# A top-2 mixture of experts whose row tiles are taken in pairs, with the first weights stationary on TensorE

**Profile.** One profiled execution on the slowest core, in us unless ns is written; L12 is line 12 of the kernel. 1 busy time (PEld: TensorE's weight loads), 2 busy tenths in 40 slices (PEclk: granted clock), 3 DMA queues, 4 the chain that ended last, 5 costly groups with the idle time before them and its releaser, 6 DMA issues. The chain is left out here.

```text
span 2439.5 us, 48023 instructions
## 1 busy us (share of the span) xinstructions
PE 2103.6 (86%) x14540; PEld 1787.6 (73%) x14541; DVE 1400.0 (57%) x2766; ACT 867.6 (36%) x1753; POOL 729.4 (30%) x586
## 2 busy tenths in 40 slices
PE   3058862699999999999999999999988897799898
PEld 2054562598989988989988989989876664689754
DVE  8976775355565554565654655655656765453222
ACT  1023443233333333333333333333334452353232
POOL 6001103205314523523442352254106010226222
PEclk9578985799999999999999999999999998799999
DMA  2005442113213312322222232232223000005232
GB/s 78 1 2 169 116 157 94 47 36 85 68 51 85 83 53 68 86 58 72 74 75 62 66 84 62 61 86 73 73 68 114 1 2 1 5 16 192 98 114 81
DMA packets 168703, 171.86 MB, mean 70 GB/s; under 512 B 74909, under 2 KB 151557, under 8 KB 167069
## 3 DMA queue, kind: packets, MB, share of 16 engines
q1 hardware_dynamic: 89820, 115.17, 15.0%
q0 software_dynamic: 78656, 53.66, 9.2%
HBM read 93.64 MB, written 75.65 MB: 69 GB/s over the span
## 5 line engine op out<-in xcount | busy, mean ns | idle before, releaser
L1469 DVE TENSOR_TENSOR mo_g_lo<-mo_ps,mo_g_hi 128x512 fp32r<-128x512 f32 x384 | 265.6, 692 | 370.1 <-ACT mo_g_hi L1279 368.1
L1198 PE MATMUL mo_ps<-mo_w_hi,mo_g_hi 128*128 x1536 | 465.1, 303 | 7.5 <-DVE mo_y L1477 7.4
L1106 POOL DMA_INDIRECT mx_sorted<-h,mo_place x192 | 259.8, 1353 | 594.9 <-issue 478.9
L1198 PE MATMUL mo_ps<-mo_w_lo,mo_g_hi 128*128 x1536 | 433.2, 282 | 0.0
L1198 PE MATMUL mo_ps<-mo_w_hi,mo_g_lo 128*128 x1536 | 433.0, 282 | 0.0
L1274 ACT ACTIVATE mo_g<-mo_g 128x512 f32<-128x512 f32 x384 | 242.8, 632 | 533.7 <-DVE mo_g L1464 528.3
L1464 DVE TENSOR_TENSOR mo_g<-mo_ps,mo_b 128x512 f32<-128x512 f32 x384 | 265.0, 690 | 212.5 <-PE mo_ps L1180 199.3
L1118 POOL DMA_INDIRECT mo_y_rows<-my_sorted,mo_place x168 | 231.0, 1375 | 367.7 <-issue 286.2
L1180 PE MATMUL mo_ps<-mo_w_hi,mo_x_hi 128*128 x768 | 306.3, 399 | 7.4 <-issue 6.4
L1180 PE MATMUL mo_ps<-mo_w_hi,mo_x_lo 128*128 x768 | 305.2, 397 | 0.0
L1180 PE MATMUL mo_ps<-mo_w_lo,mo_x_hi 128*128 x768 | 301.9, 393 | 0.0
(11 more groups left out here) (397 smaller groups left out, 3272.9 us busy)
## 6 DMA issues: line engine op xcount, KB each, us to landing
mo_x<-mx_sorted SPq DMA_DIRECT2D x192, 128.0 KB
my_sorted<-mo_y SPq DMA_DIRECT2D x192, 128.0 KB
mo_w_lo<-in_mo_w_dram SPq DMA_DIRECT2D x4, 2048.0 KB, 18.9
mx_sorted<-la_zeros SPq DMA_DIRECT2D x2, 3072.0 KB, 15.1
x_sorted<-la_zeros SPq DMA_DIRECT2D x1, 4626.0 KB, 36.9
ex_x<-x_sorted SPq DMA_DIRECT2D x36, 128.5 KB, 2.1
h_sorted<-la_zeros SPq DMA_DIRECT2D x1, 4608.0 KB, 39.5
ex_h_rows<-h_sorted SPq DMA_DIRECT2D x36, 128.0 KB, 2.0
```

The source lines that it names most:

```text
L1106: gp.indirect_dma_start(x_sorted[grp], bass.IndirectOffsetOnAxis(ap=place[:, grp, k, t:t + 1].bitcast(U32), axis=0), row_of(grp, t), None) ...
L1198: mm = pe.matmul(ps[:, Y, 256 * s:256 * s + D], gs[:, hf, 128 * f:128 * f + 128], w2[part][:, ds(e, 1), HF * hf + f, :].rearrange("p o d - ...
L1469: v.tensor_tensor(g_lo[:, hf, :], ps[:, TURN + hf, :], g_hi[:, hf, :].bitcast(F32), ALU.subtract).then_inc(lo_ok, 1)
```

**Timings so far.**

- time, median of 3 runs: 2443.45 us (2439.33 to 2443.98)
- the profiled execution's time: 2441.32 us
- its span: 2439.5 us
- PE busy: 2103.6 us (86%)
- DVE busy: 1400.0 us (57%)
- ACT busy: 867.6 us (36%)
- POOL busy: 729.4 us (30%)
- mean granted clock of TensorE: 0.936

**Reference program.**

```python
for r in range(4):
    flat = cur.reshape(-1, 256)
    logits = flat @ Wg[r] + bg[r]
    vals, idx = jax.lax.top_k(logits, 2)
    w = jax.nn.softmax(vals, axis=-1)
    cw = jnp.sum(jax.nn.one_hot(idx, 4) * w[..., None], axis=1)
    hmid = jax.nn.gelu(jnp.einsum('nh,ehf->enf', flat, W1) + b1[:, None, :])   # W1: 4 x 256 x 1024
    y = jnp.einsum('enf,efh->enh', hmid, W2) + b2[:, None, :]                  # W2: 4 x 1024 x 256
    cur = cur + jnp.einsum('ne,enh->nh', cw, y)
```

**Modification.** With NW = 24 and four experts the first 10 units of a phase are pairs of windows of one expert, and the last four are single windows; a unit is worked in four pieces of 256 hidden columns. The placement calculation puts each expert's pairs first and its remaining windows behind all pairs.

In a pair the first weights are the stationary operand and the turned x of both windows (256 columns) the moving one, so that the product comes out with the hidden columns on partitions. The expert's weights are copied ahead of that for each piece into a buffer with a fixed address: ScalarE copies the high parts, VectorE the low parts. There is no transpose of g; the bias is per partition and is added in ScalarE's gelu. A single window keeps x as the stationary operand: its raw product is copied by VectorE, turned by TensorE, and the gelu with its bias comes behind that. The turning of x has one PSUM bank instead of halves of it in turn, and y three banks. The gating of the other group moves to quarter slots.

```diff
+PAIRED = (NW - EXPERTS) // 2
+UNITS = PAIRED + NW - 2 * PAIRED
+PIECES, PW = 4, FF // 4
...
-        ROWS_AT = 4
+        ROWS_AT = 8
         TURN_AT = ROWS_AT + 1
-        CHOOSE_AT, PLACE_AT = TURN_AT + GB, TURN_AT + GB + 2
-        HF, HALF = FT // 2, FF // 2
+        CHOOSE_AT = TURN_AT + 2 * GB
...
         w_hi = sb("w_hi", [128, W1N + W2N], F32R)
-        x = sb("x", [WIN, 2, D])
-        x_hi, x_lo = sb("x_hi", [128, 2, KC, WIN], F32R), sb("x_lo", [128, 2, KC, WIN], F32R)
-        g = sb("g", [WIN, 2, HALF])
-        g_hi, g_lo = sb("g_hi", [128, 2, HALF], F32R), sb("g_lo", [128, 2, HALF], F32R)
-        y = sb("y", [WIN, 2, D])
-        b1 = sb("b1", [WIN, EXPERTS, FF])
-        b2 = sb("b2", [WIN, EXPERTS, D])
+        x = sb("x", [WIN, 2, 2, D])
+        x_part = sb("x_part", [128, 2, 2, KC, PAIR], F32R)
+        g = sb("g", [128, 2, PIECE_F * PAIR])
+        g_hi, g_lo = sb("g_hi", [128, 2, PIECE_F * PAIR], F32R), sb("g_lo", [128, 2, PIECE_F * PAIR], F32R)
+        y = sb("y", [WIN, 2, 2, D])
+        b1, b2 = sb("b1", [128, EXPERTS, FT]), sb("b2", [WIN, EXPERTS, D])
...
+        def y_bank(u, v):
+
+            return Y + (2 * min(u, PAIRED) + max(u - PAIRED, 0) + v) % Y_BANKS
+
+        def piece_of(part, p, e):
+            return w1[part][:, ds(e, 1), :, PW * p:PW * p + PW].rearrange("p o k f -> p (o k) f")
...
+            def turn_x(u, s, q, loads):
                 pe.wait_ge(x_loaded[s], loads * 16)
                 pe.wait_ge(x_lo_ok, q + 2)
-                for k in range(KC):
-                    mm = pe.transpose(ps[:, XT, 256 * s + WIN * k:256 * s + WIN * k + WIN], x[:, s, 128 * k:128 * k + 128], ident[:])
+                for v in range(windows_of(u)):
+                    for k in range(KC):
+                        at = PAIR * k + WIN * v
+                        mm = pe.transpose(ps[:, XT, at:at + WIN], x[:, s, v, 128 * k:128 * k + 128], ident[:])
                 mm.then_inc(x_turned, 1)
...
-            def hidden(s, hf, q, e):
-                if hf == 0:
+                return pe.value_load(unit_expert[0:1, n:n + 1], min_val=0, max_val=EXPERTS - 1)
+
+            def hidden(u, p, ph, e):
+                q, s = ph * UNITS + u, u % 2
+                n = q * PIECES + p
+                if p == 0:
                     pe.wait_ge(x_lo_ok, q + 3)
-                pe.wait_ge(biased, q * 2 + hf + 1)
-                at = HALF * hf
-                for a in range(KC):
-                    for part, xs in ((0, x_hi), (0, x_lo), (1, x_hi)):
-                        mm = pe.matmul(ps[:, HID + hf, :], xs[:, s, a, :],
-                                       w1[part][:, ds(e, 1), a, at:at + HALF].rearrange("p o f -> p (o f)"),
-                                       start=(a == 0 and part == 0 and xs is x_hi), stop=(a == KC - 1 and part == 1))
+                pe.wait_ge(gelu_ok, n + 1)
+                if u < PAIRED:
+                    for part_staged in (hi_staged, lo_staged):
+                        pe.wait_ge(part_staged, ph * PIECES * PAIRED + PIECES * u + p + 1)
+                    for c in range(PIECE_F):
+                        for a in range(KC):
+                            for part, xs in ((0, 0), (0, 1), (1, 0)):
+                                mm = pe.matmul(ps[:, HID + p % 2, PAIR * c:PAIR * c + PAIR], staged[:, p % 2, part, a, 128 * c:128 * c + 128],
+                                               x_part[:, s, xs, a, :], start=(a == 0 and part == 0 and xs == 0),
+                                               stop=(a == KC - 1 and part == 1))
+                else:
+                    for a in range(KC):
+                        for part, xs in ((0, 0), (0, 1), (1, 0)):
+                            mm = pe.matmul(ps[:, HID + p % 2, 0:PW], x_part[:, s, xs, a, 0:WIN],
+                                           w1[part][:, ds(e, 1), a, PW * p:PW * p + PW].rearrange("p o f -> p (o f)"),
+                                           start=(a == 0 and part == 0 and xs == 0), stop=(a == KC - 1 and part == 1))
                 mm.then_inc(hid_mult, 1)
 
-            def turn_g(hf, n):
-                pe.wait_ge(gelu_ok, n + 1)
-                pe.wait_ge(lo_ok, n + 1)
-                for f in range(HF):
-                    mm = pe.transpose(ps[:, TURN + hf, 128 * f:128 * f + 128], g[:, hf, 128 * f:128 * f + 128], ident[:])
-                mm.then_inc(g_turned, 1)
-
-            def down(s, hf, q, e):
-                if hf == 0:
-                    pe.wait_ge(y_ok, q + 2)
-                pe.wait_ge(lo_ok, q * 2 + hf + 3)
-                for f in range(HF):
-                    for part, gs in ((0, g_hi), (0, g_lo), (1, g_hi)):
-                        mm = pe.matmul(ps[:, Y, 256 * s:256 * s + D], gs[:, hf, 128 * f:128 * f + 128],
-                                       w2[part][:, ds(e, 1), HF * hf + f, :].rearrange("p o d -> p (o d)"),
-                                       start=(hf == 0 and f == 0 and part == 0 and gs is g_hi),
-                                       stop=(hf == 1 and f == HF - 1 and part == 1))
+            def turn_raw(u, p, ph):
+                pe.wait_ge(raw_ok, raw_count(u, p, ph))
+                for c in range(PIECE_F):
+                    mm = pe.transpose(ps[:, HID + p % 2, PW + 128 * c:PW + 128 * c + 128], g[:, p % 2, PW + 128 * c:PW + 128 * c + 128], ident[:])
+                mm.then_inc(raw_turned, 1)
+
+            def down(u, p, q, e):
+                n = q * PIECES + p
+                pe.wait_ge(lo_ok, n + 3)
+                for v in range(windows_of(u)):
+                    if p == 0:
+                        pe.wait_ge(y_ok, q + 1 + v)
+                    for c in range(PIECE_F):
+                        at = WIN * (windows_of(u) * c + v)
+                        for part, gs in ((0, g_hi), (0, g_lo), (1, g_hi)):
+                            mm = pe.matmul(ps[:, y_bank(u, v), 0:D], gs[:, p % 2, at:at + WIN],
+                                           w2[part][:, ds(e, 1), PIECE_F * p + c, :].rearrange("p o d -> p (o d)"),
+                                           start=(p == 0 and c == 0 and part == 0 and gs is g_hi),
+                                           stop=(p == PIECES - 1 and c == PIECE_F - 1 and part == 1))
                 mm.then_inc(y_mult, 1)
...
+                    q, s = ph * UNITS + u, u % 2
+                    for p in range(PIECES):
+                        slot = PIECES * u + p
+                        b = slot - TURN_AT
+                        gating = rnd is not None and 0 <= b < 2 * GB
+                        hidden(u, p, ph, e)
+                        if p == 0 and u == 0 and not is_at(q, 0):
+                            e_before = expert(entry_of(grp, 0) - 1)
+                        if p == 0 and u + 1 < UNITS:
+                            turn_x(u + 1, 1 - s, q + 1, ph * (UNITS // 2) + (u + 1) // 2 + 1)
+                        elif p == 0 and not is_last(ph):
+                            turn_x(0, 1 - s, q + 1, ph * (UNITS // 2) + UNITS // 2 + 1)
+                        if gating and b % 2 == 0:
+                            turn_rows(ex, other, b // 2)
+                        if gating and b % 2 == 1:
+                            logits(ex, b // 2, rnd)
+                        if rnd is not None and slot == COUNT_AT_SLOT:
+                            count(ex)
+                        if p >= 2:
+                            down(u, p - 2, q, e)
+                        elif u >= 1 or not is_at(q, 0):
+                            down(u - 1 if u else UNITS - 1, p + 2, q - 1, e_before)
+                        if u >= PAIRED:
+                            turn_raw(u, p, ph)
+                        if p == 2:
+                            e_next = expert(entry_of(grp, u + 1)) if u + 1 < UNITS else None
                     e_before, e = e, e_next
 
...
+            def stage(u, p, q, e):
+                n = q * PIECES + p
+                act.wait_ge(hid_mult, n + 2 * PIECES - 1)
+                nc.scalar.copy(staged[:, p % 2, 0], piece_of(0, p, e)).then_inc(hi_staged, 1)
...
-            def gelu(hf, n):
-                act.wait_ge(biased, n + 3)
-                nc.scalar.activation(g[:, hf, :], g[:, hf, :], ACT.Gelu_apprx_tanh).then_inc(gelu_ok, 1)
-
-            def part_g(hf, n):
-                act.wait_ge(g_turned, n + 3)
+                act.wait_ge(hid_mult, PIECES * q + PIECES)
+                nc.scalar.copy(part_of(x_part, u, s, 0), turned_of(u)).then_inc(x_hi_ok, 1)
+
+            def gelu(u, p, ph):
+                q, width = ph * UNITS + u, WIN * windows_of(u)
+                n = q * PIECES + p
+                if p == 0:
+                    act.wait_ge(bias_ok, q + 1)
+                act.wait_ge(lo_ok, n + 1)
+                if u < PAIRED:
+                    act.wait_ge(hid_mult, n + 2 * PIECES + 1)
+                else:
+                    act.wait_ge(raw_turned, raw_count(u, p, ph))
+                at = 0 if u < PAIRED else PW
+                for c in range(PIECE_F):
```

(195 more changed lines are left out.)

179 lines of the change are left out of this document (71 added, 108 removed).

**Estimate beforehand.** TensorE was taken to bound the mixture; 160 us saved on transposes less 15 for narrower steps, 25 for single windows and 12 for groups, placement and edges gave about 108 us. Forecast 2,337 us, between 2,295 and 2,400 us.

**After the run.** The kernel now needs 3.6% less time.

The changed kernel takes 2354.73 us (median of 4 runs, 2352.05 to 2358.11) against 2443.72 us before in the same rounds: the ratio is 0.9641, with a 95% interval of 0.9621 to 0.966. It is 89 us faster.

A forecast was written before the change was run, and what follows sets the result against it.

The forecast's parts named there:

- TensorE alone sets the mixture's time: Recursive mixture: TensorE busy 168.95 of 170 us, VectorE 97.84, ScalarE 64.50, so only shortening TensorE's stream counts.
- the added work of ScalarE and VectorE: Paired pieces: ScalarE under 2.2 us against TensorE's 2.9 us; VectorE trades a 0.69 us bias addition for a staging copy.
- ScalarE's work for a paired piece: Staging copy and two gelus for one: about 0.57 + 2 x 0.40 + 0.57 us, under 2.2 us with x.
- The forecast's strongest rival: Staged copies late on ScalarE: 320 paired pieces expose two times 0.25 us, 160 us, about 2,460 us; little weight, slower 0.06.
- The forecast's two terms for the pairs: Pairs on TensorE: dropped transposes of g save 160 us; splitting 512-column steps into 256-column ones costs about 15 us.
- the transposes 0.5 us per half window, 160 us: Pairs need no transposes of g: 0.44 us plus a slower first matmul saved per half window, over 320 halves.
- 15 us for splitting 512-column matmuls into 256-column ones: Six steps of 0.23 us become twelve of 0.12 us: 0.04 us more per half, over 384 halves.
- 25 us, for hand-overs of the raw product: Single windows: copy, transpose and gelu between products of only 0.7 us expose 0.2 us in each of 128 quarters.
- 12 us more for smaller groups, placement and phase edges together: Cost of smaller groups, a longer placement calculation and the phase edges: 12 us.
- The rows scattered for the next phase: A phase's 24 scattered transfers need 40 us from near 94 us; next phase's first load near 141 us just fits.
- The forecast's 108 us: Whole change: net saving of about 108 us, from 160 - 15 - 25 - 12.
- its term for the single windows: Single windows, cut into quarters: 0.2 us exposed in each of 128 quarters, 25 us.

**Why the time fell by 89 us, and which steps of the forecast held.**

**What bounds the stage.** The forecast said that TensorE alone sets the mixture's time, and that the added work of ScalarE and VectorE would fit beside it. It held: in 160 us of the changed kernel TensorE is busy for 155.6 us and ScalarE for 104.5 us, at a granted clock of 1.00; TensorE waited for the staged copies of the weights nine times in all, 14.7 us, of which 9.7 us stand where the loop over phases turns. ScalarE's work for a paired piece had been put at under 2.2 us; it came to about 2.3 us (copy 0.62, two gelus of 0.47, cast 0.62, a quarter of 0.58 for x) against 2.8 us on TensorE, so the room was smaller than forecast, but enough. The forecast's strongest rival, that the copies come late in every paired piece, did not come about. (Its 160 us on top of the predicted 2,337 us would give about 2,500 us, not the 2,460 us that it named.)

**The main cause.** In a pair of windows the first product comes out already turned, so pairs need no transposes of the hidden values. A window took 6.73 us of TensorE's stream before and takes 5.82 us in a pair; 160 of 192 windows are in pairs, which saves 160 x 0.91 = 146 us. With two pairs a phase made into four single windows, the kernel took 68.6 us more (2423.4 against 2354.7 us, a single run). That the transposes are what the pairs save is read from the two timelines; no run put them back into the pairs.

**The forecast's two terms for the pairs were both mis-sized, and the errors cancelled.** The forecast gave the transposes 0.5 us per half window, 160 us. They were worth less: of the 3.25 us of a half window of before, the first product is 1.39 us and the twelve steps of the second are 1.44 us, which leaves 0.42 us (0.35 us of transposes and the longer first step behind them), 134 us in all. The forecast had read off 0.44 us where transposes of other rows followed, so its figure already held a change to the next kind of work, and it was added once more. The forecast also charged 15 us for splitting 512-column matmuls into 256-column ones, since six steps of 0.23 us would become twelve of 0.12 us (by these rounded steps it is 0.06 us and 23 us; it took 0.04 us). Measured in a pair, twelve take 1.35 us against 1.39 us: 13 us were won, not lost. 134 + 13 = 147 us is what these two terms give, near the 146 us read window by window, and the forecast's 160 - 15 = 145 us met it by luck. That the fixed address of the staged weights makes the difference was tried with fixed-address second weights: the step stayed at 0.12 us and the time at 2352.7 us. Why a step of the first product is 0.1125 us (1.35 / 12) and one of the second 0.12 us is open.

**The single windows cost more than forecast, for a reason that it did not see.** The forecast gave them 25 us, for hand-overs of the raw product from TensorE to VectorE and back (copy, transpose, gelu), and 12 us more for smaller groups, placement and phase edges together. They take 8.2 us each (with two pairs fewer per phase the kernel took 2423.4 us), about 1.5 us above a window of before: 32 x 1.5 = 48 us. The largest part is TensorE's read of the next expert number. It stands in the third piece of a window. In a single piece, which takes 1.76 us without it, it adds 0.8 to 0.95 us in the mean; in a paired piece of 2.8 us it is all but free. With these reads made earlier, in the pairs, the kernel took 2335.3 us, 19.4 us less, and three reads more in a phase's pairs made them 0.3 us longer in all. The Trainium skill (Perfetto Trace Analysis, Sequencer Loop) says that engine instructions are pushed into a queue while a control instruction is carried out by the sequencer itself. By that rule a read costs whatever it lasts beyond the queued work, and the trace agrees: the third piece is 1.76 us without the read and 2.80 us with it. How long the read lasts, and how much work is queued when it begins, no view shows.

The wait for VectorE's copy of the raw product, which the forecast did price, is the smaller part: with the transposes made independent of it too, the kernel took 2325.1 us, 10.2 us less again (made independent of it alone, 2339.7 us, 15.1 us less), against a forecast of 25 us. Together they are 29.6 of the 48 us. What is left is 0.3 us in each undisturbed single window (7.0 against 6.73 us), whose work is cut into quarters, and more in the last single window of each phase, 8.4 us; that register arithmetic, the next phase's first read and its first staged copy make up the latter was only argued.

**The sum.** 146 us won in the pairs less 48 us in the single windows is 98 us. The stage became 93 us shorter, and the stretches around it 4 us longer: 89 us. Of the 5 us between 98 and 93 about 1 us stands where the loop over phases turns; the rest was not taken apart. The forecast's 108 us had the right net size for the pairs and 37 us for all other costs, where 57 us were measured (146 - 89). The rows scattered for the next phase were there in time, as forecast: TensorE waited for a load of x only once, ahead of the first phase. So the forecast of 2,337 us was close to 2,355 us with the right bottleneck and cause, but by errors that cancelled in the pairs, and its term for the single windows was about half of what they cost.

**What to carry to other kernels.**

When work is cut into smaller pieces, ask what TensorE's own instruction stream does between them: here a register read was all but free in pieces of 2.8 us and cost 0.8 to 0.95 us in pieces of 1.76 us, and the profile put one such gap of 0.80 us down to a gelu that the waiting product did not need. Move such reads to where the pieces are long; here that won another 19.4 us, a fifth of the 89 us of the change. And take the cost of a step from the distance between two products that embrace it, in a stretch without other work, or the change-over is counted twice.

**What the runs showed of the hardware that was not expected.**

- A read of a register from SBUF on TensorE's queue made a piece of 1.76 us 0.8 to 0.95 us longer in the mean (2.57 to 2.71 us). Three more of them in pieces of 2.8 us made a phase's pairs 0.3 us longer in all.
- A 256-column fp32r matmul stepped at 0.1125 us in the first product and at 0.120 us in the second. Whether the moving operand's address came from a register made no difference (0.12 us either way in the second product, 2352.7 against 2354.7 us).
- ScalarE's copy of 128x512 took 0.62 us from SBUF and 0.57 to 0.58 us from PSUM; VectorE's copy of 128x512 from SBUF took 0.46 us, its subtraction of the same size 0.69 us.
